# Row maxima joined one maximum later, and another order of the tail's score buffers, in an attention and mixture-of-experts block

## What was changed

`join_max` and `turn_max` of a pair, which stood behind the pair's fourth maximum, stand behind the first maximum of the next pair; those of the last pair stay behind the last maximum. VectorE's wait for the cleared `row_max` moves with the first of them. In the tail the steps take the buffers in the order (buffer of the last maximum but one, the third buffer, buffer of the last maximum), where it was (last but one, last, third). So step 57's scores wait for the exponentials of steps 54 and 55 that read the third buffer's two banks, and step 58's wait for the last maximum; the feed-forward stage's first three buffers follow the same order.

```diff
 def tail_buffer(n):
 
-    return (n - TAIL + len(MAX_FILLS)) % MAX_BUFFERS if n < TAIL + MAX_BUFFERS else MAX_BUFFERS if n == TAIL + MAX_BUFFERS else tail_buffer(n - BUFFERS)
+    early, late = (max_buffer(*fill) for fill in MAX_FILLS[-MAX_BUFFERS:])
+    return (early, MAX_BUFFERS, late)[(n - TAIL) % BUFFERS]
...
                 if n < TAIL:
                     need(pe, exp_done, exp_count(n - 1) - 1)
-                elif n < TAIL + MAX_BUFFERS:
-                    kind, last_fill = MAX_FILLS[n - TAIL - MAX_BUFFERS]
+                elif n == TAIL + 1:
+                    pe.wait_ge(exp_done, exp_count(TAIL - 1) - (1 if single_of(TAIL - 1, 1) == 0 else 0))
+                elif n < TAIL + BUFFERS:
+                    kind, last_fill = MAX_FILLS[(n - TAIL) // 2 - MAX_BUFFERS]
                     pe.wait_ge({"maxima": max_done, "turn_out": normalized, "project_out": residual_ready}[kind], last_fill + 1)
                 else:
                     pe.wait_ge(exp_done, exp_count(n - BUFFERS))
...
                     find_max(m)
                     if m == 0:
                         lay_first(2)
-                    if m == UNITS - 1:
+                    if m == UNITS:
                         dve.wait_ge(row_max_cleared, 1)
-                    if m % UNITS == UNITS - 1:
-                        join_max(m // UNITS)
-                        turn_max(m // UNITS)
+                    if m % UNITS == 0 and m > 0:
+                        join_max(m // UNITS - 1)
+                        turn_max(m // UNITS - 1)
+                    if m == ENTRIES - 1:
+                        join_max(PGS - 1)
+                        turn_max(PGS - 1)
```

## The computation

```python
def attention(x, w_qkv, w_out):            # x: 4 x 1024 x 128, 16 heads of 8
    q, k, v = split_heads(x @ w_qkv)
    scores = einsum('bhsd,bhtd->bhst', q, k) / sqrt(8)
    attn = softmax(scores, axis=-1)        # needs each query's maximum over its 1024 keys
    return merge_heads(attn @ v) @ w_out

def ffn(x, router_w, w13, w2):             # 8 experts of 256, the best two of each token
    weights, indices = top_k(softmax(x @ router_w.T), 2)
    weights = weights / (weights.sum(-1) + 1e-6)
    gate, up = split(x @ w13)              # for all experts
    y = (silu(gate) * up) @ w2
    return (y[indices] * weights).sum()

x = layernorm(x + attention(x))
x = layernorm(x + ffn(x))
```

## Baseline

| what | value |
|---|---|
| median of three runs | 152.41 us |
| the profiled execution's own time | 152.17 us |
| its span (slowest core) | 150.3 us |
| TensorE busy | 132.9 us (88%) |
| VectorE busy | 119.5 us (80%) |
| ScalarE busy | 98.1 us (65%) |
| row maxima on VectorE, 64 of them | 75.4 us, 1210 ns each |
| joins, 16 of them | 2.6 us, 164 ns each |
| transposes of the joined maxima, 16 | 3.9 us, 247 ns each |
| exponentials of one bank (`wide`), 74 | 42.8 us, 602 ns each |
| chain that ended last, by engine | PE 46%, ACT 20%, issue 15%, DVE 13% |

### Its profile

The page is one execution under the profiler, slowest core; times in us unless marked ns, Lnnn a source line. Parts: engine busy times, 40 slices in busy tenths (PEclk is TensorE's granted clock), DMA queues, the critical chain, the costliest instruction groups (busy, mean ns, idle before and its releaser), DMA issues.

```text
span 150.3 us, 4447 instructions; the slowest of 8 cores (147.7 to 150.3 us)
## 1 busy us (share of the span) xinstructions
PE 132.9 (88%) x1822; PEld 96.1 (64%) x1822; DVE 119.5 (80%) x239; ACT 98.1 (65%) x186; POOL 25.5 (17%) x35
## 2 busy tenths in 40 slices
PE   7979989888889888888899998898999999999950
PEld 5323645555456455564665655676899999999940
DVE  5089978999999999999999999852277776466872
ACT  3455338999998999989789869989543661322100
POOL 7916300311330332130000100010010100001001
PEclk9999969999999999999999999999999999999998
DMA  4861449253252300000000000000000000000000
GB/s 90 143 169 52 116 112 196 73 142 107 40 185 85 105 5 1 4 1 5 0 5 3 4 1 5 0 5 4 0 0 2 4 0 0 0 4 0 35 2 35
DMA packets 6211, 6.54 MB, mean 44 GB/s; under 512 B 1648, under 2 KB 4208, under 8 KB 6192
## 3 DMA queue, kind: packets, MB, share of 16 engines
q1 hardware_dynamic: 5408, 5.87, 15.3%
q10 hardware_dynamic: 784, 0.40, 1.4%
HBM read 4.20 MB, written 0.26 MB: 30 GB/s over the span
## 4 chain that ended last, share of the span: by engine, by line
PE 46%; ACT 20%; issue 15%; DVE 13%; DMA 2%; POOL 1%; POOLq 1%; DVEq 0%; ACTq 0%
ACT probs L765 15%; DVE maxima L864 9%; PE psO L536 6%; PE wide L518 6%; PE psO L663 5%; PE wide L621 5%; PE wide L622 4%; PE wide L623 4%; PE psO L454 4%; PE wide L492 4%; PE psM L518 2%; DMA KX<-k_parts 2%; ACT w_hi L762 2%; PE psO L460 1%; ACT oT_sb L774 1%
## 5 line engine op out<-in xcount | busy, mean ns | idle before, releaser
L864 DVE TENSOR_REDUCE maxima<-wide 128x2 f32<-128x1024 f32 x64 | 75.4, 1210 | 2.7 <-PE wide L492 2.2
L765 ACT ACTIVATE probs<-wide 128x512 f32<-128x512 f32 x74 | 42.8, 602 | 7.9 <-PE psM L518 4.9
L536 PE MATMUL psO<-probs,VX 128*32 128x128 f32 x1024 | 40.2, 278 | 0.9 <-ACT oT_sb L774 0.5
L518 PE MATMUL wide<-QX,KX 32*128 32x256 f32 x180 | 31.3, 325 | 5.1 <-ACT probs L765 3.1
L492 PE MATMUL wide<-KX,QX 32*128 32x512 f32 x128 | 32.1, 502 | 2.0 <-DVE KX L853 1.1
L536 PEld LDWEIGHTS psO<-probs,VX 128*32 128x32 f32 x1024 | 24.4, 109 | 10.6 <-ACT probs L765 2.6
L518 PEld LDWEIGHTS wide<-QX,KX 32*128 32x128 f32 x180 | 19.0, 184 | 15.2 <-ACT probs L765 9.9
L765 ACT ACTIVATE probs<-psM 128x512 f32<-128x512 f32 x38 | 22.8, 601 | 2.5 <-PE wide L518 2.0
L833 ACT ACTIVATE silu_sb<-wide 128x512 f32<-128x512 f32 x16 | 9.6, 598 | 18.7 <-PE wide L623 18.6
L518 PE MATMUL psM<-QX,KX 32*128 32x256 f32 x76 | 19.1, 331 | 2.8 <-ACT probs L765 2.0
L621 PE MATMUL wide<-x1T_hi,w_hi 128*128 128x256 f32 x64 | 19.7, 308 | 0.0
(11 more groups left out here) (120 smaller groups left out, 138.1 us busy)
## 6 DMA issues: line engine op xcount, KB each, us to landing
w_in<-w SPq DMA_DIRECT2D x8, 256.0 KB, 3.0
w_sb<-w SPq DMA_DIRECT2D x8, 128.0 KB, 3.1
KX<-k_parts SPq DMA_DIRECT2D x3, 256.0 KB, 3.7
xT_sb<-xT SPq DMA_DIRECT2D x2, 256.0 KB, 3.0
QX<-turned_max SPq DMA_DIRECT2D x32, 1.0 KB
QX<-q_parts SPq DMA_DIRECT2D x3, 128.0 KB, 2.5
KX<-k_parts ACTq DMA_DIRECT2D x2, 128.0 KB, 2.6
xres_sb<-xres SPq DMA_DIRECT2D x1, 256.0 KB, 2.8
```

The costliest lines, as they stand in the source:

```text
L518: last = nc.tensor.matmul(score_bank(n, head)[:, k * G:(k + 1) * G], KX[rows, at, keys], QX[rows, at, g * G:(g + 1) * G], start=True, stop ...
L536: last = nc.tensor.matmul(psO[at:at + VCOLS, pg % 2 * P:(pg % 2 + 1) * P], VX[:, j * KT + k, 2 * pair + head, :], probs[:, n % PBUF, head ...
L765: nc.scalar.activation(probs[:, n % PBUF, head * KT:(head + 1) * KT].rearrange("p h t -> p (h t)"), score_bank(n, head), ACT.Exp, scale=SC ...
L864: nc.vector.tensor_reduce(maxima[:, pg % 2, half, :, tile], wide[max_buffer("maxima", m)][:, :].rearrange("p (h k) -> p h k", h=2), AX_X, ...
```

## Measured

The edit cost 1.2% of the run time.

The kernel after took 154.18 us (median of 26 runs, 153.42 to 155.21) against 152.48 us for the kernel before, run beside it: a ratio of 1.0118, 95% interval 1.0096 to 1.0139. It is slower by 1.2%, where 151.5 us was forecast. Every ratio leaves out runs over 1.5% above the fastest of the same kernel, and runs in which one half of the cores was slower at a lower clock, so it is not always the quotient of the medians beside it.

The account below looks back on a forecast made before the run. ScalarE's exponentials and the score matmuls they release were taken to bound attention up to about 65 us, VectorE's maxima from 78 to 95.6 us. 152.41 - 0.4 (joins) - 0.45 (tail) = 151.56, so 151.5 us; range 150.4 to 152.6 us.

Parts of the forecast that it names:

- The shift leaves one maximum later, with some four steps in hand, which costs nothing: Attention's steady stretch: each pair's shift would leave one maximum later, with some four steps to spare, at no cost.
- The way to slower: Early pairs: join and transpose delay maxima behind the key-row wait; later shifts stall scores 0.1 us per pair, 153.8 us; chance 0.06.
- The gain on VectorE: Steady stretch, 78 to 95.6 us: the join overlaps a maximum, 0.13 us less per pair; three joins give 0.4 us.
- The range's lower end: Whole kernel: 150.4 us, if VectorE sets the pace in all 14 pairs.
- The tail: Hand-over to the tail: its second score no longer held 0.54 us by the last maximum; 0.45 us counted as gain.
- the second pair of exponentials in the tail: Tail, exponentials at 97.63: they stand behind a copy that ends at 97.49 and gain only 0.14 us.

## Looking back

### Why the prediction was wrong

The forecast was 151.5 us with a chance of 0.06 for slower by over 1%; the kernel after took 154.18 us against 152.48 us.

**The step that failed was "The shift leaves one maximum later, with some four steps in hand, which costs nothing".** The shift is the DMA that brings a pair's joined maxima to the second scoring. The step was read from the steady stretch and applied to all 16 pairs. For the first pair it is false, and this is the main cause of the outcome: with the first pair's join alone moved, and nothing else, the kernel took 154.87 us, a ratio of 1.016, and with that join alone put back into the kernel after, 152.27 us, a ratio of 1.000. The diff's effect goes through the sync engine. Its program is a list in fixed order: wait for the first pair's transposed maxima, issue the shift's two transfers, then issue the last row of the keys. The key row has nothing to do with the join, yet it was issued 0.97 us after it was computed, where before it was issued at once (at 17.91 instead of 16.73 us of the trace). TensorE then stood 0.60 us for the shift and 1.04 us for the key row, where it had stood 0.70 us for the key row alone. No run issued the key row ahead of the shift, so how the loss divides between the two is not shown. The Trainium skill says, in "DMA: Bandwidth & Descriptors", section "Issuing engines are not separate DMA queues", that issuing from several engines saves only the time it takes a sequencer to start the transfers. Here the trace has that time: 1.37 us for the shift's two, and beside it the wait ahead of them, which was what moved.

**Most of the loss in the device time is TensorE's clock.** During the second of these waits or up to 1.8 us behind it the granted clock fell from 1.00 to 0.50 (the lower of its two levels, 1.2 GHz, instead of 2.4 GHz) on every core of the profiled execution, for about 3 us on the best and 10 us on the worst. With 12 products of zeros put into the two waits of the kernel after, and the transfers as late as there, the clock stayed at 1.00 on all cores, and the kernel took 152.10 us instead of 154.18: the clock cost 1.3 us on the median core and 2.1 us on the slowest. Core against core it comes out alike: with the first join alone moved, the way from the key-row matmul to the last join took 74.75 us on the one core that kept full clock, and 1.3 to 2.6 us more on the seven that did not. The prediction had no clock in it at all, although the page of before has a 6 in that very slice of its clock row. "TensorE: Matmul & The Clock Gate", section "HAM oscillation — how this bites in real kernels", of the Trainium skill describes a matmul kernel that waits for a DMA behind each batch of products and runs the next batch on the lower clock. The trace agrees that the lower clock follows such waits; but the waits of that kernel are put at about 3 to 5 us, and here 0.60 and 1.04 us came before the fall, so for this kernel the measurement decides.

**The way to slower was named, but for another reason and with another size.** The prediction's rival said that the join, no longer hidden in VectorE's wait for key rows, would delay the maxima behind it, and that a later shift would cost 0.1 us for each pair. VectorE's own time behind that wait was not the matter: the next maximum behind the late key row stood 1.44 us for TensorE (core 4 of the kernel after). The per-pair cost is nil for most pairs and up to 1.47 us for one, the fourth pair's shift. "Some four steps in hand" was too much there: on one core of the kernel before, the shift was issued 34.02 - 29.90 = 4.12 us ahead of its reader, about three steps; moved, it would have had 2.70 us and took 35.50 - 31.33 = 4.17 us. Expert weights are issued on both sides of it; that they slow it was not tested. Moved alone, this join made the kernel slower by 0.3% (interval 0.04 to 0.57%). This way to slower was priced at 153.8 us, outside the stated range of 150.4 to 152.6 us.

**The gain on VectorE was right in its mechanism and too large in its sum.** Forecast were 0.13 us for each join and 0.4 us for three. One join measured 0.12 to 0.13 us (the gap between maxima around a join went from 0.39 to 0.41 us to 0.26 to 0.28 us, on all cores), but at full clock and with only the later joins moved the way from the key-row matmul to the last join became only 0.17 us shorter. Two joins, not three, gave their part behind 79.6 us, and 0.09 us had been lost by then; what took that was not traced. The range's lower end does not follow from its own terms: 152.41 - 0.45 - 14 x 0.13 is 150.1 us, not 150.4.

**The tail came out as forecast in its sum.** 0.45 us were counted; from the last join to the first gate matmul it went from 8.00 to 7.50 us, with the tail's change alone (7.51 us) and in the kernel after. TensorE no longer stands 0.54 us for the last maximum. One of its steps missed: the second pair of exponentials in the tail, said to gain only 0.14 us behind a copy, gained 0.46 us against the last join (2.00 to 1.54 us), and 0.51 us with the tail's change alone.

**Summed on the median core:** 149.0 us before, less 0.5 to 0.7 us (the median core's gain with the first eight joins put back; tail and joins as one core shows them), plus 1.3 us of clock, gives 149.6 to 149.8; measured are 150.8. The remaining 1.0 to 1.2 us are an estimate, by difference, of what the later transfers take by themselves. Two other figures fit it. With the first join alone moved, the median core took 2.6 us more (151.6 us), against 1.3 + 1.0 to 1.2. And from the first matmul for maxima to the key-row matmul it took 10.6 to 10.7 us on the eight cores before and 11.4 to 11.7 us on the eight after, 0.9 us more; the waits at step 12 (0.19 to 0.42 us on three cores of the kernel after) are part of the rest.

**Why the gains do not show in the device time** (ratio 0.9997, interval 0.9959 to 1.0036, with the first eight joins put back, where the median core took 148.6 against 149.1 us) is in part a matter of which runs are compared. Four of its 11 compared runs have a core with a mean clock of 0.958; the kernel before has such runs too, 5 of 24, but they took 153.77 us or more and are not compared. The other 7 runs have a median of 151.91 us against 152.54 us, 0.6 us less. That is a count made afterwards on few runs, and no test. Open is what gives a core such a clock in one run and not in the next, though nothing of its start was changed.

### What to carry to other kernels

When an instruction is moved, follow not only who waits for its result but what else stands behind that wait in the same engine's program: on an engine that issues DMAs, a later wait can hold up a transfer that has nothing to do with it, here by 0.97 us. Judge "slack" for the first iterations apart from the steady state, since a loop-wide move acts there too, and look for the smallest slack among all the transfers, not the usual one. Where TensorE must wait in a pipeline's start, look at the granted clock behind the wait: here 0.9 us more of standing was followed by a lower clock that cost 1.3 us on the median core and 2.1 us on the slowest, and 12 products without use in the waits took that back.

### What the runs showed of the hardware

- Two waits of 0.42 to 0.60 us and 1.04 to 1.22 us, with 0.5 us of matmuls between them, came before a halved clock on all eight cores of the kernel after, and on seven of eight with the first join alone moved; the eighth kept 1.00 with waits of 0.58 and 1.03 us. A single wait of 0.62 to 0.74 us left the clock at 1.00 on seven of eight cores of the kernel before and halved it on the eighth (core 3, whose wait was 0.70 us and whose span was 150.3 us against 148.8 us for the next). Over the five profiled kernels with this single wait, it came before a halved clock on 7 of 40 cores.
- The lower clock outlasted its cause many times over: with the second wait's end at 20.45 us, core 4 got full clock again at about 30.7 us, although TensorE was busy in the whole of 21 to 30 us.
- The same small shift transfer let its reader start 3.1 us after the end of its issue in one pair (the fourth, first join put back, core 6), after a wait of 1.47 us; in its other pairs, where the issue had ended 1.4 us or more ahead of the reader, the reader did not wait.
